# The last batch's feed-forward layer moved among the experts of the batch before it

### What does this kernel compute?

```python
x = x + L0_xattn(layernorm(x), ctx)            # x1
x = x + L0_ffn(layernorm(x))                   # x2: the layer that is moved
x = x + L1_xattn(layernorm(x), ctx)            # x3
x = x + L1_ffn(layernorm(x))                   # experts

def L0_ffn(x, w1, conv_w, conv_b, w2):
    h = bit_linear(x, w1)                      # 128 -> 512, rows rounded to 127 steps
    h = silu(depthwise_conv1d(h, conv_w, conv_b))   # 3 taps along the tokens
    return bit_linear(h, w2)                   # 512 -> 128, rows rounded again

def L1_ffn(x):
    weights = normalised top 4 of 16 experts, from the 2 best of 4 groups, * 2.5
    y = sum_e weights[e] * (silu(x @ w_gate[e]) * (x @ w_up[e])) @ w_down[e]
    return y + (silu(x @ sw_gate) * (x @ sw_up)) @ sw_down
```

### What was edited?

For batch 7 (`last_batch`) the feed-forward layer uses the banks A0 and A1 in place of F0, F1 and M1. In iteration 7 its steps are put among those of the experts of batch 6, on all four engines; iteration 8 begins with the mixing matrix and the second attention of batch 7. All other batches keep their order. On ScalarE the loads of the table of activation functions between iterations 7 and 8 fall away.

```diff
+        def up_banks(b):
+            return A if last_batch(b) else F
+        def ffn_banks(b):
+            return A if last_batch(b) else F
+        def scale_bank(b):
+            return A[1] if last_batch(b) else MB[1]
...
# GpSimd
-            def weigh(b, nxt2):
+            def weigh(b, nxt2, last=None):
                 for c in range(EC):
+                    if last is not None and c == 5:
+                        norm("l3", last)
+                        residual2(last)
...
# ScalarE
+            def last_moe(b, n):
+                experts(b, 0)
+                ffn_in(n)
+                experts(b, 1)
+                ffn_mid(n, 0)
+                ffn_mid(n, 1)
+                experts(b, 2)
+                ffn_tanh(n, 0)
+                ffn_tanh(n, 1)
+                experts(b, 3)
+                experts(b, 4)
+                turned(b)
+                experts(b, 5)
+                ffn_out(n)
+                weights(b, 0)
+                weights(b, 1)
+                experts(b, 6)
+                weights(b, 2)
+                experts(b, 7)
+                weights(b, 3)
+                experts(b, 8)
...
# TensorE
             def ffn_in(b):
                 have(pe, "q1_int", b)
+                if last_batch(b):
+                    have(pe, "probs", b)
+                else:
...
+            def last_experts(b, n):
+                gate_up(b, 0)
+                ffn_in(n)
+                gate_up(b, 1)
+                ffn_up(n, 0)
+                ffn_up(n, 1)
+                gate_up(b, 2)
+                gate_up(b, 3)
+                gate_up(b, 4)
+                ffn_turn(n)
+                turn_weights(b)
+                gate_up(b, 5)
+                ffn_scale(n)
+                combine(b, 0)
+                combine(b, 1)
+                gate_up(b, 6)
+                down(b, 0)
+                ffn_down(n)
+                combine(b, 2)
+                down(b, 1)
+                gate_up(b, 7)
+                down(b, 2)
+                combine(b, 3)
+                down(b, 3)
+                gate_up(b, 8)
+                for c in range(4, MC):
+                    down(b, c)
...
# VectorE
+                if last is not None:     # inside route(b, rows, last): after these steps of the 21
+                    between.update({6: lambda: (ffn_take(last, 0), ffn_take(last, 1)),
+                                    10: lambda: (gate_by_up(b, 1), ffn_conv(last, 0), ffn_conv(last, 1)),
+                                    14: lambda: (ffn_silu(last, 0), ffn_silu(last, 1))})
...
+            def last_norm_and_route(b, n):
+                norm_apply("l2", x1, n)
+                ffn_max(n)
+                ffn_quant(n)
+                route(b, None, n)
+                ffn_quant2(n)
+                gate_by_up(b, 3)
+                gate_by_up(b, 4)
+                ffn_round2(n)
+                gate_by_up(b, 5)
+                add2(n)
+                norm3(n)
+                gate_by_up(b, 6)
+                norm_apply("l3", x2, n)
+                gate_by_up(b, 7)
+                gate_by_up(b, 8)
```

More of the change, by code:

```diff
@@ L232, in front_bank, with last_batch @@
             return F[1] if isinstance(b, int) and b == 0 else MB[1]
+        def last_batch(b):
+            return isinstance(b, int) and b == B - 1
+        def up_banks(b):
[4 more added lines that the diff above has]
+            return A[1] if last_batch(b) else MB[1]
         def product_banks(k):
@@ L497, in iteration @@
                     split_low(t + 1)
-                if stage2:
+                if stage1 and stage2:
                     norm("l3", t - 1)
                     residual2(t - 1)
+                if stage2:
                     norm("l4", t - 1)
@@ L506, in iteration @@
                 if stage2:
-                    weigh(t - 1, nxt2)
+                    weigh(t - 1, nxt2, t if stage1 and not nxt else None)
             def own_biases():
@@ L583, in ffn_in @@
                 have(act, "h_ps", b - 1)
-                nc.scalar.activation(q1T[:, :], F[0][:, 0:P].bitcast(BF16), ACT.Copy).then_inc(sem["q1T_sb"], 1)
+                nc.scalar.activation(q1T[:, :], ffn_banks(b)[0][:, 0:P].bitcast(BF16), ACT.Copy).then_inc(sem["q1T_sb"], 1)
                 have(act, "q1b_ps", b)
                 have(act, "h_sb", b - 1)
-                nc.scalar.activation(q1b[:, :], MB[1][:, 0:S], ACT.Copy).then_inc(sem["q1b_sb"], 1)
+                nc.scalar.activation(q1b[:, :], scale_bank(b)[:, 0:S], ACT.Copy).then_inc(sem["q1b_sb"], 1)
                 have(act, "x1", b)
@@ L609, in ffn_out @@
                 have(act, "q2_big", b - 1)
-                nc.scalar.activation(q2b[:, :], F[0][:, 0:S], ACT.Copy).then_inc(sem["q2b_sb"], 1)
+                nc.scalar.activation(q2b[:, :], ffn_banks(b)[0][:, 0:S], ACT.Copy).then_inc(sem["q2b_sb"], 1)
             def gram(b):
@@ L654, in weights, with turned @@
                     .then_inc(sem["cb_sb"], 1)
+            def turned(b):
+                have(act, "cT_ps", b)
+                have(act, "cb_ps", b - 1)
+                nc.scalar.activation(cT[:, :], MB[2][0:96, 0:P].bitcast(BF16), ACT.Copy).then_inc(sem["cT_sb"], 1)
             def moe(b):
@@ L658, in moe @@
                     experts(b, c)
-                have(act, "cT_ps", b)
-                have(act, "cb_ps", b - 1)
-                nc.scalar.activation(cT[:, :], MB[2][0:96, 0:P].bitcast(BF16), ACT.Copy).then_inc(sem["cT_sb"], 1)
+                turned(b)
                 weights(b, 0)
@@ L667, in moe @@
                         weights(b, (c - AHEAD) // 2 + 2)
-                nc.scalar.preload_act_table_set("exp_and_others")
+            def last_moe(b, n):
[9 more added lines that the diff above has]
+                experts(b, 4)
+                turned(b)
+                experts(b, 5)
[7 more added lines that the diff above has]
+                experts(b, 8)
             nc.scalar.preload_act_table_set("exp_and_others")
@@ L740, in iteration @@
                     gram(t)
+                if stage1 and stage2:
+                    nc.scalar.preload_act_table_set("silu_and_others")
                 if stage2:
-                    nc.scalar.preload_act_table_set("silu_and_others")
                     attend(t - 1)
@@ L753, in iteration @@
                     logits(t - 1)
+                if stage1 and not nxt:
+                    last_moe(t - 1, t)
+                elif stage2:
                     experts(t - 1, 0)
                     experts(t - 1, 1)
-                if stage2:
                     moe(t - 1)
+                if nxt:
+                    nc.scalar.preload_act_table_set("exp_and_others")
             front(0)
@@ L890, in ffn_in @@
                 have(pe, "q1_int", b)
-                have(pe, "m_b", b - 1)
-                have(pe, "p_sb", b)
+                if last_batch(b):
+                    have(pe, "probs", b)
+                else:
+                    have(pe, "m_b", b - 1)
+                    have(pe, "p_sb", b)
                 for t in range(T):
-                    last = pe.transpose(F[0][:, 0:P].bitcast(BF16)[:, P * t:P * t + P], int1[:, t, :], identb[:, :])
+                    last = pe.transpose(ffn_banks(b)[0][:, 0:P].bitcast(BF16)[:, P * t:P * t + P], int1[:, t, :], identb[:, :])
                 last.then_inc(sem["q1T_ps"], 1)
@@ L897, in ffn_in @@
                 for t in range(T):
-                    last = pe.matmul(MB[1][:, P * t:P * t + P], iv1[:, t:t + 1].broadcast_to([P, P]), ident[:, :],
+                    last = pe.matmul(scale_bank(b)[:, P * t:P * t + P], iv1[:, t:t + 1].broadcast_to([P, P]), ident[:, :],
                                      start=True, stop=True)
@@ L904, in ffn_up @@
                     have(pe, "q1T_sb", b)
+                elif last_batch(b):
+                    have(pe, "q1b_sb", b)
                 else:
@@ L908, in ffn_up @@
                     c = 2 * f + i
-                    last = pe.matmul(F[f][:, S * i:S * i + S], w1q[:, P * c:P * c + P], q1T[:, :],
+                    last = pe.matmul(up_banks(b)[f][:, S * i:S * i + S], w1q[:, P * c:P * c + P], q1T[:, :],
                                      start=True, stop=True)
@@ L917, in ffn_turn @@
                     for c in range(HC):
-                        last = pe.transpose(F[t][:, P * c:P * c + P], hc[:, c, P * t:P * t + P], ident[:, :])
+                        last = pe.transpose(ffn_banks(b)[t][:, P * c:P * c + P], hc[:, c, P * t:P * t + P], ident[:, :])
                     last.then_inc(sem["hT_ps"], 1)
@@ L924, in ffn_scale @@
                 for t in range(T):
-                    last = pe.matmul(F[0][:, P * t:P * t + P], s2[:, t:t + 1].broadcast_to([P, P]), ident[:, :],
+                    last = pe.matmul(ffn_banks(b)[0][:, P * t:P * t + P], s2[:, t:t + 1].broadcast_to([P, P]), ident[:, :],
                                      start=True, stop=True)
@@ L933, in ffn_down @@
                     for c in range(HC):
```

(27 more changed lines are left out.)

### Where does the old version spend its time?

The page is one execution under the profiler, slowest core; times in us unless marked ns, Lnnn a source line. Parts: engine busy times, 40 slices in busy tenths (PEclk is TensorE's granted clock), DMA queues, the critical chain, the costliest instruction groups (busy, mean ns, idle before and its releaser), DMA issues.

```text
span 416.0 us, 14323 instructions
## 1 busy us (share of the span) xinstructions
PE 356.4 (86%) x5508; PEld 270.4 (65%) x5508; DVE 305.3 (73%) x1031; ACT 198.3 (48%) x403; POOL 116.1 (28%) x185
## 2 busy tenths in 40 slices
PE   1968988999998998989999999899999988882586
PEld 1835656776766686767776777667676766682366
DVE  6726869868796878788778878687868785667352
ACT  5504414653573358435754376436643564463024
POOL 3501613232322161216032503333231303140205
PEclk9965996999999999999999999999999999896589
DMA  6662253131013100410041003200120000000000
GB/s 192 186 148 77 61 145 125 50 82 36 16 40 89 39 2 27 110 38 0 20 114 40 0 14 88 62 11 14 58 78 1 8 10 3 2 13 0 2 0 13
DMA packets 21850, 20.94 MB, mean 50 GB/s; under 512 B 4408, under 2 KB 19000, under 8 KB 21816
## 3 DMA queue, kind: packets, MB, share of 16 engines
q1 hardware_dynamic: 21112, 18.06, 15.3%
q10 hardware_dynamic: 704, 2.43, 2.0%
HBM read 16.09 MB, written 4.24 MB: 49 GB/s over the span
## 4 chain that ended last, share of the span: by engine, by line
PE 38%; DVE 27%; issue 19%; POOL 6%; ACT 4%; DMA 2%; DVEq 2%; SPq 2%; POOLq 0%; ACTq 0%
PE F L1045 7%; POOL l_rs_s L460 3%; PE A L834 3%; DVE l_xn_s L1304 3%; PE M L1013 2%; DVE hc L1398 2%; PE A L828 2%; PE M L1014 2%; PE F L1013 2%; DVE am L1415 2%; DVE hc L1402 2%; PE F L1014 2%; PE A L853 1%; DVE rden_s L1345 1%; ACT PT L578 1%
## 5 line engine op out<-in xcount | busy, mean ns | idle before, releaser
L491 POOL TENSOR_TENSOR inter<-inter,cbs 128x256 f32<-128x256 f32 x64 | 45.1, 735 | 80.5 <-ACT cbs L653 79.9
L1329 DVE TENSOR_REDUCE mx<-A 128x4 f32<-128x384 f32 x64 | 35.1, 552 | 14.7 <-PE A L834 14.4
L1045 PE MATMUL F<-md_s,inter 128*128 128x128 f32 x288 | 44.2, 283 | 0.5 <-POOL inter L491 0.5
L1045 PEld LDWEIGHTS F<-md_s,inter 128*128 128x128 f32 x288 | 38.6, 193 | 4.7 <-POOL inter L491 2.4
L578 ACT ACTIVATE PT<-A 128x512 f32<-128x512 f32 x64 | 34.5, 592 | 10.0 <-PE A L858 9.8
L457 POOL TENSOR_TENSOR l_ve_s<-l_mv_s,eps 128x2 f32<-128x2 f32 x32 | 6.3, 197 | 110.7 <-DVE l_mv_s L1299 110.7
L646 ACT ACTIVATE ga<-M 128x256 f32<-128x256 f32 x48 | 18.4, 383 | 37.3 <-PE M L1014 37.3
L1304 DVE TENSOR_SCALAR l_xn_s<-x_s,l_mv_s,l_rs_s 128x128 f32<-128x128 f32 x64 | 25.0, 431 | 12.7 <-POOL l_rs_s L460 12.7
L1013 PE MATMUL M<-x4T,mg_s 128*128 128x256 f32 x96 | 32.6, 422 | 0.0
L471 POOL TENSOR_TENSOR rem<-qk,parts_s 128x512 f32<-128x512 f32 x8 | 9.3, 1162 | 82.3 <-ACT qk L564 82.3
L828 PE MATMUL A<-mask_s,identb 128*128 128x384 bf16 x64 | 22.5, 351 | 9.3 <-DVE mx L1329 4.1
(11 more groups left out here) (250 smaller groups left out, 864.3 us busy)
## 6 DMA issues: line engine op xcount, KB each, us to landing
K<-kd SPq DMA_DIRECT2D x44, 80.0 KB, 2.6
Q<-qd SPq DMA_DIRECT2D x48, 64.0 KB, 2.5
qd<-parts_s SPq DMA_DIRECT2D x24, 64.0 KB, 1.5
kd<-parts_s SPq DMA_DIRECT2D x24, 64.0 KB, 1.6
x_s<-in_x SPq DMA_DIRECT2D x8, 128.0 KB, 2.2
ctxT_s<-in_ctxT SPq DMA_DIRECT2D x8, 128.0 KB, 2.1
ctxn<-in_ctx SPq DMA_DIRECT2D x8, 128.0 KB, 2.3
ctx_all<-in_ctxT SPq DMA_DIRECT2D x1, 1024.0 KB, 8.4
```

The lines of the kernel that those rows point to most:

```text
L491: pool.tensor_tensor(inter[:, c, :], inter[:, c, :], cbs[:, c % 4, :], ALU.mult)\
L1045: last = pe.matmul(Y[:, P * t:P * t + P], inter[:, c, P * t:P * t + P], md[:, c, :], start=(c == 0 and t == 0), stop=(c == MC - 1), skip_g ...
L1329: v.tensor_reduce(mx[:, HG * hg:HG * hg + HG, t], A[(k + 1) % 2][:, 0:HG * KT] .rearrange("p (h c) -> p h c", c=KT), AX.X, ALU.max).then_i ...
```

### How long did it take before?

| | before |
|---|---|
| median of three runs | 418.49 us |
| the profiled execution's own time | 417.85 us |
| its span | 416.0 us |
| TensorE busy | 356.4 us (86%) |
| VectorE busy | 305.3 us (73%) |
| ScalarE busy | 198.3 us (48%) |
| GpSimd busy | 116.1 us (28%) |
| mean granted TensorE clock | 0.943 |

### What did the forecast say?

It took one serial chain across engines as the bound, not any engine's throughput. 4.5 us gained at x3, about 1 from the clock, less 0.6 for a half clock: net 4.9 us, so 413.6 us, range 410.0 to 417.0.

### What happened to the run time?

Run time went down by 0.9%.

The kernel after the change takes 414.48 us (median of 20 runs), the kernel before 418.52 us (20 runs beside it). The ratio is 0.991, with a 95% interval of 0.989 to 0.993, so the change gives 4.0 us, or 0.9%. The profiled execution's span is 412.5 us against 416.0.

What follows compares the result with a forecast made beforehand.

Steps and rivals of the forecast that it cites:

- 4.5 us gained at x3: Batch 7's x3, at 391.2 us before, was to come at about 386.7: 4.5 us gained.
- 1 more from the clock in the last routing: Denser work gives the last routing a clock above 0.50, worth about 1 us on its transposes and logits.
- 0.6 lost to a half clock in the new stage: TensorE waits some 5 us for SiLU mid-stage; a half clock there may take 0.6 us back.
- The router back by about 2 us: Quantising batch 7 first on VectorE pushes batch 6's router back by about 2 us.
- The combining weights turned at about 370 us instead of 360.4: Takes, convolution and SiLU inside the router push this turn from 360.4 to about 370 us; GpSimd's weighing starts only then.
- Batch 6's output at about 383 us: Late weighing, 0.7 us a chunk, with batch 7's norm and residual (1.6 us) amid it: output about 383 instead of 371.9.
- About 3.7 us from that output to x3: Behind batch 6's output: mixing matrix no longer hidden (2.6 us), its copy, a turn and the attention, about 3.7 us.
- The way to the other side: In-order queues stall each other, TensorE at half clock throughout: stage 38 us or more, time 419.8 us; slower 0.06.

Runs made afterwards that it cites:

- the kernel with the clock held: The kernel after plus unused TensorE products in two gaps (16 before batch 7's hidden values are turned, 12 before the last router's turn): 414.14 us, ratio 0.986.

### Why was the prediction right?

The prediction was 413.6 us with a range of 410.0 to 417.0; the measured time is 414.5.

The main cause of the measured outcome: batch 7's feed-forward layer and batch 6's experts are two chains that go from engine to engine (VectorE was idle for 6.1 of the one's 18.6 us and 7.8 of the other's 18.8), and they now run at the same time. From batch 7's second normalisation to its x3 the kernel before takes 37.4 us and the kernel after 33.5. With the banks changed and the table loads taken away, but the old order kept, it takes 36.6 us. So 3.0 of the 3.9 us are the order's, and 0.9 come from the rest, most of it (0.7) from an up product that no longer waits for batch 6's output. The order also raised TensorE's clock (0.90 over the stretch, where it was 0.78). By an estimate from the four TensorE steps before x3 that ran at half clock in the kernel before, up to 1.6 us of the 3.0 may be that; no run separates the two.

The prediction's sum was 4.5 us gained at x3, 1 more from the clock in the last routing, 0.6 lost to a half clock in the new stage: 4.9. Measured in the profiled pair it is 3.9 for the first and third together, as forecast, and 0.35 for the second: 4.3. The medians differ by 4.0.

Point by point:

- **"The router back by about 2 us", by batch 7's quantising in front of it: right.** Its first step begins 2.42 us after the second normalisation's start, where it was 0.52.
- **The combining weights turned at about 370 us instead of 360.4: right.** It was 369.9 (0.7 us of it the later start), since VectorE makes the takes, the convolution and the SiLU inside the router.
- **Batch 6's output at about 383 us: right within 0.6 us.** It came at 384.3, in an execution that had reached the stage 0.7 us later. The weighing sets that time: with batch 7's normalisation and residual put behind the weighing, GpSimd ended 1.7 us earlier and the stretch fell to 31.9 us, although the feed-forward layer's normalised output came 2.7 us later. But the prediction never added up its 13 us between the turn and the output; it named 5.6 for eight weighings and 1.6 for what stands among them. Measured are 14.4: 4.3 until the first weighing, 8.9 for the weighing, 1.2 from its end to the output. The 8.9 hold a break of 2.3 us instead of 1.6, since GpSimd also waits 0.7 us for VectorE in it. Three of the eight weighings took 0.91 to 1.13 us instead of 0.73, beside steps of VectorE that took longer too. The prediction had no term for that; it adds 0.75 us.
- **About 3.7 us from that output to x3, the mixing matrix no longer hidden: right.** It was 3.64 us from the start of the output's sum.
- **4.5 us gained at x3: right.** Less the 0.6 for a half clock in the stage, which the prediction took off afterwards, that is 3.9, and 3.93 was measured.
- **"About 1 us" back from a higher clock in the last routing: mis-sized.** It gave 0.35 us in the profiled execution, and not even that is steady: with the same code behind x3, two kernels with the new order needed 0.4 us more there than the kernel before. TensorE stands idle for 3.0 us before the last router's turn in the new order too. The granted clock fell to half (1.2 GHz) at 392 us, just where the last router's logits and the first gate products stand, and stayed there until 395.5. The mechanism (a half clock makes those steps longer) is real: with unused products in that gap the router's end came 1.4 us sooner after x3, 10.69 us instead of 12.09. But then the clock fell 8 us later, and 0.5 us was left, no more than executions differ there.
- **A half clock of 0.6 us in the new stage: right in kind.** TensorE waited 4.05 us for the SiLU, the clock fell at 368 us and was full again at 375. With unused products in that gap it fell 4 us later, and the stretch was 0.4 us shorter. What a stage in this order without any half clock would take wasn't measured.
- **The way to the other side, a stage of 38 us with queues stalling each other: it happened in kind, not in size.** The stage of batch 6's experts did grow from 18.6 to 30.3 us, but what stood behind it fell from 18.8 to 3.2, and the clock was at half for 7 us only. (The prediction's 419.8 us for this way needs a stage of 38.7 us; its 38 give 419.1.)

What the prediction didn't ask is why so much is given back: 18.8 us of feed-forward layer were put beside 18.6 us of experts, and 3.9 were gained. VectorE has 23 us of work in the two, so about 23 us is the least that any order of this work could reach. Of the 10.5 us between that and 33.5, the one other order that was run took 3.0 away. With GpSimd's normalisation put behind the weighing the kernel took 413.3 us and the stretch 31.9; with the router run through first as well, 412.0 and 30.5. The weighing then ended 8.3 us earlier, and the feed-forward layer's own chain ended the stage. What holds the rest wasn't tested.

### What carries over to other kernels?

Two chains that hop between engines can be laid over each other even where the engines look 86% and 73% busy: read the waits of that stage, not the shares of the span. When they share an in-order queue, look for the short steps that another engine waits for (here the router, whose result starts 6 us of weighing) and put them first. The two reorderings that did so took the stretch from 33.5 to 31.9 and then to 30.5 us, the second with a higher clock besides. Expect a spell of half clock behind an idle gap of TensorE to move with the gap; filling two gaps with unused products only put it off by 4 and 8 us here.

### What did the runs show of the hardware?

VectorE's and GpSimd's steps take longer when they run beside each other on operands in the main memory of the core. The rounding of the second quantising (L1437 before, L1522 after) shows it; the columns are the shortest, median and longest duration in ns, and the first and last start. First all batches of the kernel before:

```profile
L1437 DVE TENSOR_SCALAR int<-th_s x16: 412/414/420, 80.6 to 384.4; 128x512 bf16<-128x512 f32 x16
```

then the kernel after, batch 7 alone, with GpSimd weighing beside it, and GpSimd's first four weighings:

```profile
L1522 DVE TENSOR_SCALAR int<-th_s x2: 947/948/949, 374.7 to 375.6; 128x512 bf16<-128x512 f32 x2
```

```profile
L510 POOL TENSOR_TENSOR inter<-inter,cbs x4: 726/906/1127, 374.2 to 377.1; 128x256 f32<-128x256 f32 x4
```

Both lose here: 948 ns where it was 414, and up to 1127 where the eight weighings of batch 6 in the kernel before took 723 to 731. With the router first the weighing met the convolution: four of its eight steps took 825 to 948 ns instead of 477, and the weighings beside them 817 to 912. It isn't always both. One weighing of that kernel took 1714 ns beside steps of VectorE that kept their 678 and 407. And in the kernel before, batch 7's first quantising stood beside the weighing: a step of 128x2 took 675 ns instead of 169, and the weighings stayed at 731 or less. So the change didn't bring this contention in; it moved it to where GpSimd is waited for.

The Trainium skill, page "SBUF — State Buffer", section "Who interferes with whom", says that a VectorE instruction with two inputs in that memory contends with a GpSimd instruction that reads there, and that with one in a two-port mode whoever issues first has the shared ports for the whole instruction while the other waits. The two-input convolution agrees with that: it was held up, and so were the weighings. The one-input rounding was held up too, which agrees if it ran in a two-port mode. Its 414 ns for 128x512, where a two-input step of that size takes 688, fit that; no row names the mode.

The granted clock also goes with how single executions differ. Of the 20 of the kernel after, the fastest (412.89 us) had a mean of 0.967 and the slowest (418.74) 0.943. The difference arises ahead of the change too. The kernel with the router first reached the first mark at 357.48 us and the kernel before at 353.74, with the same instructions up to there. From 40 to 80 us the clock was 0.91 in the kernel before:

```profile
40.00:80.00 40.00, 35.34 (x853) 24.13 (x855) 32.48 (x76) 19.02 (x41) 14.03 (x14) 0.91 0.30 93
```

and 0.79 in the other:

```profile
40.00:80.00 40.00, 35.18 (x711) 22.77 (x703) 28.82 (x69) 15.98 (x35) 11.86 (x12) 0.79 0.28 86
```

That goes with the delay, but doesn't give its size: the kernel with the clock held had 0.79 there too and reached the first mark at 355.59. No run here varied it alone.
